# Bias rows by matmul, a new order of frequency groups and an earlier halving in a Fourier block kernel

## The chip, the core and the metric

The kernel runs on one core of a Trainium2 chip. The metric is the device time of one execution in microseconds (us). Below, PE is TensorE, DVE is VectorE, ACT is ScalarE, POOL is GpSimd, and SP is the engine that issues the DMAs. SBUF is the on-chip memory of 128 partitions, PSUM the eight banks that PE writes. fp32r is a form of fp32 that PE multiplies in one instruction where fp32 takes two.

## The reference

For an image batch x of shape 4 x 128 x 128 x 768 the reference computes, with eight blocks of 96 channels:

```python
xf = rfft2(x, axes=(1, 2), norm='ortho')          # 128 x 65 complex frequencies
o1r = relu(xr @ w1[0] - xi @ w1[1] + b1[0])       # block by block, 96 x 96
o1i = relu(xi @ w1[0] + xr @ w1[1] + b1[1])
o2r = o1r @ w2[0] - o1i @ w2[1] + b2[0]
o2i = o1i @ w2[0] + o1r @ w2[1] + b2[1]
o = softshrink(o2, 0.01)
out = irfft2(o, s=(128, 128), axes=(1, 2), norm='ortho') + x
```

## The kernel before

One image with one block of channels is a unit; there are 32. Two buffers of x alternate (par 0 and 1). All transforms are matmuls with constant matrices (`mats`, `iw_high`, `iw_low`). The loop of each engine holds four units in its body, and runs seven times; one unit stands ahead of it for most engines and three or four behind.

PE's order in a unit is: `layers`, the first two groups of stage A of the next unit, `inverse` (stages E and F), the other 22 groups of stage A, and `late` (stage F of the last two chunks). Stage A (L759) transforms four image rows a group along the width. ACT (L504, L505) and DVE (L623 to L627) copy its results into `spectrum`. Each group has a PSUM bank: banks 2 and 3 for the first two, then 4, 7, 5, 6 in turn (`bank_a`). Stage F writes banks 0, 1 and 7 in turn, and DVE adds its result to x (L690, L694), which increments `f_added`. Chunk 20 uses bank 7.

`layers` goes over 17 groups of four frequencies (`GROUPS`). Group 2, called `REAL`, holds frequencies 0 and 64, and fills half of a full group; so group 2 has half of the matmuls. For each group stage B (L777 with `whole`, L789 with `halved`) applies w1, DVE copies the result (L652 in group 1, else L654), stage C (L806) transforms along the height, ACT (L531, L534) and DVE (L667) apply bias and relu, stage D (L821, L831) applies w2. Ahead of D, DVE seeds the PSUM banks with b2 (L677, `seeded`), so that D's matmuls accumulate on it. ACT (L525) and DVE (L662) apply the softshrink. ACT gathers `whole` and `halved` from `spectrum` (L475 to L497), one group ahead. In the first eight groups DVE also unfolds the finished x of the unit before (L596 to L602), and in the next six it negates parts of the weights of the next unit (`prepare_step`, L610 and L614).

The hand-over from stage A to the layers is shared. DVE gathers the outer part of group 0 while stage A still runs (L634 to L637), and the inner part behind its last copies (L641, which increments `early_gathered`, then L642 and L643, which increments `first_halved`); ACT gathers the rest of it (L483). Stage B of group 0 waits for `early_gathered` and for L483. DVE's two late additions follow L643.

POOL does two things. `halve` (L454) multiplies a third of the unit's x by 0.5 in one instruction of 128 x 3072 elements, in place. `fold` (L437 to L446) prepares the next x in that buffer once its DMAs have landed. SP stores and loads x in four pieces a unit, and loads the weights (`load_w`, L373) behind the stores of the first piece.

Of the kernel before, what the change touches and what calls it, by code (L numbers as in the profile page):

```python
# [7 lines left out]
F32 = mybir.dt.float32  # L8
F32R = mybir.dt.float32r
# [12 lines left out]

GROUPS = [(1, 2, 3, 4), (5, 6, 7, 8), (0, None, HALF, None)] + [tuple(range(k, k + 4)) for k in range(9, HALF - 3, 4)]
GROUPS += [(HALF - 3, HALF - 2, HALF - 1, None)]
NS = len(GROUPS)
REAL = 2


PITCH = SIZE + 4
# [128 lines left out]
def fourier_mlp(nc, x, w1, b1, w2, b2, dft, out):  # L160
    with ExitStack() as ctx:
        def sb(name, shape, dtype=F32):
            return ctx.enter_context(nc.sbuf_tensor(name, shape, dtype))
# [39 lines left out]
        b1t = [sb(f"b1t{i}", [SIZE, 3]) for i in range(2)]  # L203


        b2_rows = [sb(f"b2_rows{i}", [SIZE, 2, BLOCK]) for i in range(2)]
        psum = ctx.enter_context(nc.psum_tensor("psum", [SIZE, 8, 512], F32))

# [7 lines left out]
        AHEAD = 2  # L216

        def bank_a(at):

            return bank(2 + at if at < AHEAD else (4, 7, 5, 6)[(at - AHEAD) % 4])  # L220

        def banks_b(s):

# [1 line left out]

        def bank_b(s, k):

            if s == 1:
                return bank_d(s)[:, 2 * k:2 * k + 2]
            return bank(banks_b(s) + k // 2)[:, (k % 2) * 2 * BLOCK:(k % 2 + 1) * 2 * BLOCK]  # L230

        def both_b(s, i=None):
            if s == 1:

                return psum[:, banks_b(s):banks_b(s) + 2, 4 * i * SIZE // 2:4 * (i + 1) * SIZE // 2].rearrange(
                    "p y (r n) -> p y r n", r=2)[:, :, :, 0:BLOCK]
            return psum[:, banks_b(s):banks_b(s) + 2, 0:4 * BLOCK].rearrange("p y (i o) -> p i y o", i=2)


# [39 lines left out]
        x_folded = [sem(f"x_folded{i}") for i in range(2)]  # L279
        x_stored = [[sem(f"x_stored{i}_{p}") for p in range(NP)] for i in range(2)]  # L280
        w_loaded = [sem(f"w_loaded{i}") for i in range(2)]
        W_LOADS = 7 + 3 * len(SEGMENTS) + 1
        W_SIGNS = 2 + len(NEGATED)
        mats_loaded, iw_loaded = sem("mats_loaded"), sem("iw_loaded")
        iw_split = sem("iw_split")
# [7 lines left out]
        b_done, b_copied = sem("b_done"), sem("b_copied")  # L293
        c_done, relu_done = sem("c_done"), sem("relu_done")
        d_done, excess_done, shrunk = sem("d_done"), sem("excess_done"), sem("shrunk")
        seeded = sem("seeded")
        flip_done, flip_copied = sem("flip_done"), sem("flip_copied")
        e_done, high_copied, low_copied = sem("e_done"), sem("high_copied"), sem("low_copied")
        f_done, f_added, f_late_added = sem("f_done"), sem("f_added"), sem("f_late_added")
# [64 lines left out]
        def _(sp):  # L364
# [4 lines left out]
            def load_w(m, par):  # L369
                blk = (m % PER_IMAGE) * 2 + par  # L370

                def put(dst, src):
                    sp.dma_start(dst, src).then_inc(w_loaded[par], 16)  # L373

                put(w1_whole[par][0:BLOCK], w1[:, blk].rearrange("r i o -> i r o"))
                for t, lo, rows in ((w1_whole, BLOCK, slice(HALF, BLOCK)), (w1_halved, 0, slice(0, HALF)),
                                    (w1_halved, HALF, slice(0, HALF))):
                    for half in range(2):
                        put(t[par][lo:lo + rows.stop - rows.start, half], w1[half ^ 1, blk, rows])
                for (tile, lo, hi, r, c), col in zip(SEGMENTS, W2_COLUMNS):  # L380
                    rows = slice(c, c + hi - lo)
                    for half in range(2):

                        put(w2t[par][lo:hi, col + half * BLOCK:col + (half + 1) * BLOCK], w2[half ^ r, blk, rows])
                    with nc.allow_non_contiguous_dma(reason="a bias on each partition"):
                        put(b1t[par][lo:hi, tile:tile + 1], b1[r, blk, rows].unsqueeze(1))
                put(b2_rows[par][:, :, :], b2[:, blk].partition_broadcast(SIZE))

            def store_piece(m, par, p):
                sp.wait_ge(unfolded, (m * 2 + par) * NP + (p + 1))  # L390
# [31 lines left out]
        def _(pool):  # L422
# [25 lines left out]

            def halve(n, par):


                part = xs[par][:, :, BLOCK:]
                pool.wait_ge(first_halved, n + 1)
                pool.tensor_tensor(part, part, half[:, :].unsqueeze(2).broadcast_to([SIZE, TILE_ROWS, THIRD]),  # L454
                                   ALU.mult).then_inc(x_halved, 1)

# [103 lines left out]
        @block.vector  # L560
        def _(dve):
            dve.memset(over[:, :], -LAMBDA).then_inc(padding_set, 1)
            iw = excess[:, :, :].rearrange("p a b -> p (a b)")[:, 0:2 * SIZE].rearrange("p (a b) -> p a b", a=2)
            dve.wait_ge(iw_loaded, 16)
            dve.tensor_copy(iw_high[:, :, :], iw).then_inc(iw_split, 1)
# [37 lines left out]

            def prepare_step(m, par, k):

                if k == 0:
                    dve.wait_ge(w_loaded[par], (m + 1) * W_LOADS * 16)
                if k < 2:
                    part = (w1_whole[par][BLOCK:SIZE, 0], w1_halved[par][:, 0])[k]
                    dve.tensor_scalar(part, part, -1.0, None, ALU.mult).then_inc(w_negated, 1)  # L610
                else:
                    lo, hi, col = NEGATED[k - 2]
                    part = w2t[par][lo:hi, col:col + BLOCK]
                    dve.tensor_scalar(part, part, -1.0, None, ALU.mult).then_inc(w_negated, 1)  # L614

            def forward(n):
                dve.memset(U[0:BLOCK, 0:HALF + 1, SIZE + 2:SIZE + 4], 0.0).then_inc(u_zeroed, 1)
# [26 lines left out]
            def layers(m, par, n, first, last):  # L644
                for s in range(NS + 2):
                    if s < NS:
                        k = pairs(s)
                        dve.wait_ge(b_done, n * NS + (s + 1))
                        if s == 1:
                            for i in range(2):  # L650
                                flat = mixed[s % 2][:, i].rearrange("p y (r o) -> p y r o", r=2)
                                copied = dve.tensor_copy(flat, both_b(s, i))  # L652
                        else:
                            copied = dve.tensor_copy(mixed[s % 2][:, 0:k], both_b(s)[:, 0:k])  # L654
                        copied.then_inc(b_copied, 1)
                    for stage in ("sums", "tiles") if s < NS else ("tiles", "sums"):
                        if stage == "sums" and s >= 2:
                            t, rows = s - 2, rows_d(s - 2)
# [5 lines left out]
                        if stage == "tiles" and 1 <= s <= NS:  # L664
# [1 line left out]
                            dve.wait_ge(c_done, n * NS + (t + 1))  # L666
                            dve.tensor_scalar(middle[t % 2][:, 0:pairs(t)], middle_c[:, 0:pairs(t)], b1t[par][:, 1:2], 0.0,  # L667
                                              ALU.add, ALU.max).then_inc(middle_done, 1)
                    if s < NS:


                        k = rows_d(s) // 2
                        if s == 1:
                            dve.wait_ge(b_copied, n * NS + 2)
                        elif s >= 2:
                            dve.wait_ge(shrunk, n * NS + (s - 1))
                        dve.tensor_copy(bank_d(s).rearrange("p (k r) c -> p k r c", r=2)[:, 0:k],  # L677
                                        b2_rows[par][:, :, :].unsqueeze(1).broadcast_to([SIZE, k, 2, BLOCK])).then_inc(seeded, 1)

                    if s < 2 * NP and not first:  # L680
                        unfold_step(n - 1, 1 - par, s)

                    if 2 * NP <= s < 2 * NP + W_SIGNS and not last:
                        prepare_step(m + par, 1 - par, s - 2 * NP)
            def add(par, n, q):

# [31 lines left out]
                layers(m, par, n, False, last)  # L718


            for k in range(W_SIGNS):
                prepare_step(0, 0, k)
            forward(0)
            layers(0, 0, 0, True, False)
# [12 lines left out]
        def _(pe):  # L737
# [3 lines left out]
            def stage_a(m, par, n, first, end, end_of=None):  # L741
                for at, g in list(enumerate(A_ORDER))[first:end]:
                    if at % (NA // NP) == 0:
                        pe.wait_ge(x_folded[par], m * NFOLD + 2 * (at // (NA // NP) + 1))
                    if at >= AHEAD + 4:

                        if at % 2 == 0:
                            pe.wait_ge(act_copied, n * len(A_ACT) + (at // 2 - 1))
                        else:
                            pe.wait_ge(dve_copied, n * len(A_DVE) + (at // 2 - 1))  # L750
                    elif end_of is not None and at == AHEAD + 1:

                        pe.wait_ge(f_added, end_of * NF + (NF - 1))
                    elif end_of is not None and at >= AHEAD:

                        pe.wait_ge(low_copied, end_of * NQ + (NQ - 2 if at == AHEAD else NQ + at - AHEAD - 3))
                    for i, j in enumerate(group_rows(*g)):

                        last = pe.matmul(bank_a(at)[:, i * SIZE:(i + 1) * SIZE], xs[par][:, j, :],  # L759
                                         mat(FW_EVEN if g[0] < NP else FW_ODD), start=i == 0, stop=True, skip_group_check=True)  # L760
# [52 lines left out]
                return w2t[par][rows, tile * 2 * BLOCK:(tile + 1) * 2 * BLOCK].rearrange("p (r c) -> p r c", r=2)  # L813

            def stage_d_outer(par, n, s):
                pe.wait_ge(relu_done, n * (2 * NS) + (2 * s + 1))
                pe.wait_ge(seeded, n * NS + (s + 1))
                for k in columns(s):
                    if k == 2:
                        pe.wait_ge(relu_done, n * (2 * NS) + (2 * s + 2))  # L820
# [78 lines left out]

            pe.wait_ge(iw_split, 2)  # L900
            pe.wait_ge(mats_loaded, 16)
            pe.wait_ge(padding_set, 1)
# [26 lines left out]
```

## Time and profile before

| | us |
|---|---|
| median of 3 runs (lowest, highest) | 5115.13 (5112.94, 5115.37) |
| the profiled execution's own time | 5115.37 |
| its span from first to last instruction | 5113.6 |
| PE matmuls busy | 4987.4 |
| DVE busy | 3817.9 |
| ACT busy | 2996.2 |
| POOL busy | 1435.3 |

The mean granted clock of TensorE is 0.993 of full speed. Busy times are unions of the times of instructions; PE's matmuls are pipelined, so their single durations overlap. A unit takes about 157 us.

### The profile page before, as it was taken

Reading aid. Unit: us, or ns where it says so; the run is one execution under the profiler, and the core shown is the slowest. Engines: PE = TensorE matmul, PEld = TensorE weight load, DVE = VectorE, ACT = ScalarE, POOL = GpSimd, SP = SyncE. Lnnn points to the kernel's source line nnn. Section 1 sums busy time; section 2 is a strip of 40 time slices with the busy share of each in tenths; the row PEclk is TensorE's granted clock in tenths of the full one; section 3 lists DMA queues with packets and bytes.
Section 4 is the critical chain, followed back from the end, with each engine's and each line's share of the span. In section 5 each row is a group of like instructions: output and inputs, shape, how many; then the busy total and the mean of one; then the engine's idle time right before and its main releaser. Section 6 shows DMA issues by size and latency. Waiting matters only on the chain.

```text
span 5113.6 us, 113221 instructions
## 1 busy us (share of the span) xinstructions
PE 4987.4 (98%) x40000; PEld 4673.5 (91%) x40000; DVE 3817.9 (75%) x6159; ACT 2996.2 (59%) x5409; POOL 1435.3 (28%) x905
## 2 busy tenths in 40 slices
PE   6999999999999999999999999999999999999997
PEld 5999999999999999999999999999999999999996
DVE  5777777777777777777778777787777777777875
ACT  4555655556655566555566555665556655556653
POOL 3033222333223332133331233312333222333220
PEclk8999999999999999999999999999999999999998
DMA  5044432344323444234443234432344422444322
GB/s 113 16 90 105 105 69 54 88 105 105 85 51 87 93 104 103 53 70 90 105 105 71 61 79 105 105 84 63 76 92 105 101 59 66 90 105 104 79 65 61
DMA packets 1699718, 430.29 MB, mean 84 GB/s; under 512 B 1698848, under 2 KB 1698976, under 8 KB 1699104
## 3 DMA queue, kind: packets, MB, share of 16 engines
q1 hardware_dynamic: 1699104, 422.42, 37.7%
q8 instruction: 346, 5.67, 0.5%
q14 instruction: 268, 2.20, 0.1%
HBM read 220.84 MB, written 201.33 MB: 83 GB/s over the span
## 4 chain that ended last, share of the span: by engine, by line
PE 92%; DVE 6%; issue 1%; SPq 1%; ACT 0%; DMA 0%; DVEq 0%; ACTq 0%
PE psum L806 14%; PE psum L759 13%; PE psum L848 13%; PE psum L777 13%; PE psum L821 13%; PE psum L831 8%; PE psum L789 6%; PE psum L858 3%; PE psum L859 3%; PE psum L860 3%; DVE psum L677 1%; DVE x L602 1%; DVE x L597 1%; DVE mixed L654 1%; DVE x L596 1%
## 5 line engine op out<-in xcount | busy, mean ns | idle before, releaser
L654 DVE COPY mixed<-psum 128x768 f32<-128x768 f32 (+1 forms) x512 | 477.3, 932 | 742.4 <-PE psum L789 742.4
L542 ACT ACTIVATE sums_high<-psum 128x512 fp32r<-128x512 f32 x768 | 459.7, 599 | 729.6 <-PE psum L848 729.6
L806 PEld LDWEIGHTS psum<-mats,mixed 128*128 128x128 f32 x6272 | 744.0, 191 | 121.2 <-issue 113.0
L806 PE MATMUL psum<-mats,mixed 128*128 128x128 f32 x6272 | 841.8, 283 | 0.0
L777 PE MATMUL psum<-w_whole,whole 128*128 128x192 f32 x4160 | 783.5, 330 | 40.4 <-DVE mixed L654 14.5
L821 PE MATMUL psum<-w2t,hidden 128*128 128x192 f32 x4160 | 771.7, 328 | 0.0
L759 PE MATMUL psum<-mats,x 128*128 128x128 f32 x6144 | 704.4, 276 | 44.0 <-DVE spectrum L627 28.3
L848 PE MATMUL psum<-mats,spectrum 128*128 128x128 f32 x6144 | 743.7, 275 | 1.8 <-DVE spectrum L662 1.7
L759 PEld LDWEIGHTS psum<-mats,x 128*128 128x128 f32 x6144 | 695.5, 193 | 51.4 <-DVE spectrum L627 28.5
L777 PEld LDWEIGHTS psum<-w_whole,whole 128*128 128x128 f32 x4160 | 672.3, 197 | 64.7 <-issue 32.6
L848 PEld LDWEIGHTS psum<-mats,spectrum 128*128 128x128 f32 x6144 | 714.6, 192 | 2.7 <-DVE spectrum L662 1.9
L700 DVE TENSOR_TENSOR sums_low<-psum,sums_high 128x512 fp32r<-128x512 f32 x768 | 531.1, 692 | 246.5 <-ACT sums_high L542 246.3
L821 PEld LDWEIGHTS psum<-w2t,hidden 128*128 128x128 f32 x4160 | 685.9, 190 | 13.5 <-issue 7.2
L525 ACT ACTIVATE excess<-psum,over 128x768 f32<-128x768 f32 (+1 forms) x544 | 481.7, 886 | 352.8 <-PE psum L831 350.5
L531 ACT ACTIVATE hidden<-psum,b1t 128x256 f32<-128x256 f32 (+1 forms) x544 | 254.6, 468 | 689.0 <-PE psum L806 689.0
L454 POOL TENSOR_TENSOR x<-x,half 128x3072 f32<-128x3072 f32 x32 | 169.9, 5308 | 1731.5 <-DVE halved L643 1731.5
L662 DVE SCALAR_TENSOR_TENSOR spectrum<-psum,excess 128x768 f32<-128x768 f32 (+1 forms) x512 | 480.7, 939 | 117.4 <-ACT excess L525 113.0
L677 DVE COPY psum<-b_rows 128x768 f32<-128x768 f32 (+1 forms) x544 | 504.1, 927 | 0.0
L831 PE MATMUL psum<-w2t,middle 64*128 64x192 f32 x4160 | 490.3, 350 | 4.9 <-DVE middle L667 4.4
L858 PE MATMUL psum<-sums_high,iw_high 128*128 128x260 f32 (+1 forms) x1536 | 461.8, 301 | 0.0
L831 PEld LDWEIGHTS psum<-w2t,middle 64*128 64x128 f32 x4160 | 330.0, 186 | 129.0 <-issue 116.8
L446 POOL TENSOR_TENSOR x<-x,doubled 128x640 f32<-128x640 f32 (+1 forms) x248 | 442.7, 1785 | 17.0
(76 smaller groups left out, 7498.2 us busy)
## 6 DMA issues: line engine op xcount, KB each, us to landing
x<-x SPq DMA_DIRECT2D x736, 192.0 KB, 2.9
out<-x SPq DMA_DIRECT2D x736, 192.0 KB, 2.6
x<-x SPq DMA_DIRECT2D x736, 64.0 KB, 2.7
out<-x SPq DMA_DIRECT2D x736, 64.0 KB, 2.3
x<-x SPq DMA_DIRECT2D x32, 144.0 KB, 2.8
w2t<-L_conv_w SPq DMA_DIRECT2D x128, 36.0 KB, 1.8
out<-x SPq DMA_DIRECT2D x32, 144.0 KB, 2.3
x<-x SPq DMA_DIRECT2D x64, 48.0 KB, 2.3
```

What stands on the lines that cost most here:

```text
L525: act.activation(excess[:, :, 0:rows_d(t)], parts_d(t), ACT.Relu, bias=over[:, 0:1]).then_inc(excess_done, 1)
L654: copied = dve.tensor_copy(mixed[s % 2][:, 0:k], both_b(s)[:, 0:k])
L662: dve.scalar_tensor_tensor(dst, parts_d(t), LAMBDA, excess[:, :, 0:rows], op0=ALU.add, op1=ALU.min).then_inc(shrunk, 1)
L677: dve.tensor_copy(bank_d(s).rearrange("p (k r) c -> p k r c", r=2)[:, 0:k], b2_rows[par][:, :, :].unsqueeze(1).broadcast_to([SIZE, k, 2, B ...
L700: dve.tensor_tensor(sums_low[:, q % RING], bank_e(q), sums_high[:, q % RING], ALU.subtract).then_inc(low_copied, 1)
L759: last = pe.matmul(bank_a(at)[:, i * SIZE:(i + 1) * SIZE], xs[par][:, j, :], mat(FW_EVEN if g[0] < NP else FW_ODD), start=i == 0, stop=Tru ...
L777: pe.matmul(bank_b(s, k), whole[s % 2][:, k // 2, :, k % 2], w1_whole[par][:, :, :].rearrange("p r o -> p (r o)"), start=k % 2 == 0, stop= ...
L806: last = pe.matmul(out[tile], flat[:, tile * SIZE:(tile + 1) * SIZE], mat(FH), start=True, stop=True)
L821: pe.matmul(sums_d(s, k), hidden[s % 2][:, k // 2, k % 2], w2_tile(par, slice(0, SIZE), 2 * (k // 2)), start=False, stop=False, skip_group ...
L831: last = pe.matmul(sums_d(s, i + 2 * y), middle[s % 2][rows, i], w2_tile(par, rows, 1), start=False, stop=True, skip_group_check=True)
L848: last = pe.matmul(bank_e(q)[:, :, i], U[:, q * CHUNK + i, 4:], mat(IH_FIRST if q * CHUNK < THIRD else IH), start=True, stop=True)
L858: pe.matmul(out, iw_high[:, j], high, start=True, stop=False)
```

## The change

- The real group moves from place 2 to place 1 (`REAL = 1`), and frequencies 5 to 8 from place 1 to place 2.
- For groups 0 and 1 PE writes b2 into the banks with two fp32r matmuls of 384 columns each, from `picks` (two rows of ones) and `b2_parts` (b2 split into a high part in row 0 and the rest in row 32). DVE seeds only groups 2 to 16. Three DVE steps a unit make the split (`prepare_step`, now nine steps, up to group 16), and `load_w` issues two more DMAs.
- Group 1's stage B has the same layout in its banks as the other groups, and one copy.
- POOL's `halve` waits for `a_done` of the unit's last group of stage A and not for `first_halved`.
- Stage A's banks from its third group on are 7, 4, 5, 6 in turn; the third group waits for `f_added`, the fourth for nothing. Each matmul of a group has the start flag, where before only the first had.

```diff
-GROUPS = [(1, 2, 3, 4), (5, 6, 7, 8), (0, None, HALF, None)] + [tuple(range(k, k + 4)) for k in range(9, HALF - 3, 4)]
+GROUPS = [(1, 2, 3, 4), (0, None, HALF, None)] + [tuple(range(k, k + 4)) for k in range(5, HALF - 3, 4)]
-REAL = 2
+REAL = 1
...
+        LOW_ROW = 32
+        b2t = [sb(f"b2t{i}", [LOW_ROW + 1, 2 * BLOCK]) for i in range(2)]
+        b2_high = sb("b2_high", [LOW_ROW + 1, 2 * BLOCK], F32R)
+        b2_parts = sb("b2_parts", [SIZE, 2 * BLOCK], F32R)
+        picks = sb("picks", [SIZE, SIZE], F32R)
...
-            return bank(2 + at if at < AHEAD else (4, 7, 5, 6)[(at - AHEAD) % 4])
+            return bank(2 + at if at < AHEAD else 4 + (at + 1) % 4)
...
+                for row in (0, LOW_ROW):
+                    put(b2t[par][row:row + 1, :].rearrange("p (r c) -> p r c", r=2), b2[:, blk].unsqueeze(0))
...
                 part = xs[par][:, :, BLOCK:]
-                pool.wait_ge(first_halved, n + 1)
+                pool.wait_ge(a_done, n * NA + NA)
...
+                elif k == W_SIGNS:
+                    dve.tensor_copy(b2_parts[0:1, :], b2t[par][0:1, :]).then_inc(b2_split, 1)
+                elif k == W_SIGNS + 1:
+                    dve.tensor_copy(b2_high[LOW_ROW:, :], b2t[par][LOW_ROW:, :]).then_inc(b2_split, 1)
+                else:
+                    dve.wait_ge(b2_split, n * 3 + 2)
+                    dve.tensor_tensor(b2_parts[LOW_ROW:LOW_ROW + 1, :], b2t[par][LOW_ROW:, :], b2_high[LOW_ROW:, :],
+                                      ALU.subtract).then_inc(b2_split, 1)
...
-                        if s == 1:
-                            for i in range(2):
-                                flat = mixed[s % 2][:, i].rearrange("p y (r o) -> p y r o", r=2)
-                                copied = dve.tensor_copy(flat, both_b(s, i))
-                        else:
-                            copied = dve.tensor_copy(mixed[s % 2][:, 0:k], both_b(s)[:, 0:k])
-                        copied.then_inc(b_copied, 1)
+                        dve.tensor_copy(mixed[s % 2][:, 0:k], both_b(s)[:, 0:k]).then_inc(b_copied, 1)
...
-                    elif end_of is not None and at == AHEAD + 1:
+                    elif end_of is not None and at == AHEAD:
 
                         pe.wait_ge(f_added, end_of * NF + (NF - 1))
-                    elif end_of is not None and at >= AHEAD:
-
-                        pe.wait_ge(low_copied, end_of * NQ + (NQ - 2 if at == AHEAD else NQ + at - AHEAD - 3))
+                    elif end_of is not None and at > AHEAD + 1:
+
+                        pe.wait_ge(low_copied, end_of * NQ + (NQ + at - AHEAD - 3))
...
             def stage_d_outer(par, n, s):
+                if s == 0:
+                    pe.wait_ge(b2_split, n * 3 + 3)
                 pe.wait_ge(relu_done, n * (2 * NS) + (2 * s + 1))
-                pe.wait_ge(seeded, n * NS + (s + 1))
+                if s >= 2:
+                    pe.wait_ge(seeded, n * (NS - 2) + (s - 1))
+                else:
+                    bias = b2_parts[:, :].rearrange("p (r c) -> p r c", r=2).unsqueeze(1).broadcast_to([SIZE, 2, 2, BLOCK])
+                    for y in range(2):
+                        pe.matmul(bank_d(s)[:, 4 * y:4 * y + 4].rearrange("p (k r) c -> p k r c", r=2), picks[:, :], bias,
+                                  start=True, stop=False, skip_group_check=True)
```

## Rows read from the trace of the kernel before

**Rows 1.** The page, shares of the chain that ended last, by engine.

```profile
PE 92%; DVE 6%; issue 1%; SPq 1%; ACT 0%; DMA 0%; DVEq 0%; ACTq 0%
```

**Rows 2.** The chain in order of time, two units: start us, us, what.

```profile
2454.34 1.54 PE psum L806 x12
2455.87 1.31 PE psum L777 x8
2457.18 1.30 PE psum L821 x8
2458.48 0.85 PE psum L831 x8
2459.33 0.65 PE psum L789 x8
...
2591.28 1.54 PE psum L806 x12
...
2611.94 1.53 PE psum L806 x12
```

**Rows 3.** Timeline of an ordinary hand-over: start us, us, engine, line, what [idle before].

```profile
2426.28 0.69 DVE L626 COPY spectrum<-psum 96x512 f32<-96x512 f32 x1 [0.58 <-PE psum L759]
...
2427.71 0.22 DVE L641 COPY whole<-spectrum 32x132 f32<-32x132 f32 x1
...
2427.96 0.21 DVE L642 COPY halved<-spectrum 64x66 f32<-64x66 f32 x1
...
2428.08 1.58 PE L777 MATMUL psum<-w_whole,whole 128*128 128x192 f32 x8 [0.42 <-ACT whole L483]
...
2428.48 5.31 POOL L454 TENSOR_TENSOR x<-x,half 128x3072 f32<-128x3072 f32 x1 [52.03 <-DVE halved L643]
...
2432.30 1.54 DVE L596 TENSOR_TENSOR x<-x 128x32 f32<-128x32 f32 x1
```

**Rows 4.** Timeline of a hand-over at a loop jump.

```profile
2583.03 0.28 PE L859 MATMUL psum<-sums_low,iw_high 128*128 128x260 f32 x1
...
2583.11 0.69 DVE L626 COPY spectrum<-psum 96x512 f32<-96x512 f32 x1 [0.58 <-PE psum L759]
2583.15 0.28 PE L860 MATMUL psum<-sums_high,iw_low 128*128 128x260 f32 x1
...
2586.49 1.57 PE L777 MATMUL psum<-w_whole,whole 128*128 128x192 f32 x8 [1.99 <-ACT whole L495]
...
2590.69 0.18 DVE L596 TENSOR_TENSOR x<-x 128x32 f32<-128x32 f32 x1
```

**Rows 5.** The view of waits: who waited <- for whom: us in total, times, longest.

```profile
PE psum L777 <- ACT whole L495: 12.6, 6, 2.2
...
PEld psum L759 <- POOL x L446: 0.7, 3, 0.2
```

**Rows 6.** L614: the line in the whole trace (ns min/median/max), then beside POOL.

```profile
L614 DVE TENSOR_SCALAR w2t<-w2t x128: 191/488/1865, 48.5 to 4859.9; 32x96 f32<-32x96 f32 x64, 64x96 f32<-64x96 f32 x64
...
2502.78 0.62 DVE L614 TENSOR_SCALAR w2t<-w2t 64x96 f32<-64x96 f32 x1
...
2501.51 1.82 POOL L446 TENSOR_TENSOR x<-x,doubled 128x768 f32<-128x768 f32 x1
```

**Rows 7.** Timeline where stage A follows stage F.

```profile
2406.39 5.78 PE L759 MATMUL psum<-mats,x 128*128 128x128 f32 x50
...
2406.88 0.28 DVE L694 TENSOR_TENSOR x<-x,psum 128x128 f32<-128x128 f32 x1
```

**Rows 8.** The hand-over at 3843: two chain pieces, and a slice (PEclk behind POOL).

```profile
3843.32 1.58 PE psum L777 x8
...
3849.69 1.53 PE psum L806 x12
...
3845.00:3846.00 1.00, 1.00 (x8) 0.98 (x8) 0.00 (x0) 0.00 (x0) 1.00 (x1) 0.50 0.00 0
```

**Rows 9.** Timeline of DVE, group 16 of the same unit.

```profile
2516.13 0.96 DVE L654 COPY mixed<-psum 128x768 f32<-128x768 f32 x1 [2.22 <-PE psum L789]
```

More of the change, by code:

```diff
@@ L226, in bank_b, with both_b @@
         def bank_b(s, k):
-            if s == 1:
-                return bank_d(s)[:, 2 * k:2 * k + 2]
             return bank(banks_b(s) + k // 2)[:, (k % 2) * 2 * BLOCK:(k % 2 + 1) * 2 * BLOCK]
[L232 to L236, printed above, removed]
+        def both_b(s):
             return psum[:, banks_b(s):banks_b(s) + 2, 0:4 * BLOCK].rearrange("p y (i o) -> p i y o", i=2)
@@ L281, in fourier_mlp @@
         w_loaded = [sem(f"w_loaded{i}") for i in range(2)]
-        W_LOADS = 7 + 3 * len(SEGMENTS) + 1
+        W_LOADS = 7 + 3 * len(SEGMENTS) + 3
         W_SIGNS = 2 + len(NEGATED)
@@ L295, in fourier_mlp @@
         d_done, excess_done, shrunk = sem("d_done"), sem("excess_done"), sem("shrunk")
-        seeded = sem("seeded")
+        b2_split, seeded = sem("b2_split"), sem("seeded")
         flip_done, flip_copied = sem("flip_done"), sem("flip_copied")
@@ L562, in _ @@
             dve.memset(over[:, :], -LAMBDA).then_inc(padding_set, 1)
+            dve.memset(b2_parts[:, :].bitcast(F32), 0.0).then_inc(padding_set, 1)
+            dve.memset(picks[:, :].bitcast(F32), 0.0).then_inc(padding_set, 1)
+            dve.wait_ge(padding_set, 3)
+            for row in (0, LOW_ROW):
+                dve.memset(picks[row:row + 1, :].bitcast(F32), 1.0).then_inc(padding_set, 1)
             iw = excess[:, :, :].rearrange("p a b -> p (a b)")[:, 0:2 * SIZE].rearrange("p (a b) -> p a b", a=2)
@@ L604, in prepare_step @@
             def prepare_step(m, par, k):
+                n = m * 2 + par
                 if k == 0:
@@ L610, in prepare_step @@
                     dve.tensor_scalar(part, part, -1.0, None, ALU.mult).then_inc(w_negated, 1)
-                else:
+                elif k < W_SIGNS:
                     lo, hi, col = NEGATED[k - 2]
@@ L614, in prepare_step @@
                     dve.tensor_scalar(part, part, -1.0, None, ALU.mult).then_inc(w_negated, 1)
+                elif k == W_SIGNS:
[6 more added lines that the diff above has]
+                                      ALU.subtract).then_inc(b2_split, 1)
+            PREPARE = W_SIGNS + 3
             def forward(n):
@@ L648, in layers @@
                         dve.wait_ge(b_done, n * NS + (s + 1))
-                        if s == 1:
-                            for i in range(2):
-                                flat = mixed[s % 2][:, i].rearrange("p y (r o) -> p y r o", r=2)
-                                copied = dve.tensor_copy(flat, both_b(s, i))
-                        else:
-                            copied = dve.tensor_copy(mixed[s % 2][:, 0:k], both_b(s)[:, 0:k])
-                        copied.then_inc(b_copied, 1)
+                        dve.tensor_copy(mixed[s % 2][:, 0:k], both_b(s)[:, 0:k]).then_inc(b_copied, 1)
                     for stage in ("sums", "tiles") if s < NS else ("tiles", "sums"):
@@ L668, in layers @@
                                               ALU.add, ALU.max).then_inc(middle_done, 1)
-                    if s < NS:
+                    if 2 <= s < NS:
                         k = rows_d(s) // 2
[L673 to L676, printed above, removed]
+                        dve.wait_ge(shrunk, n * NS + (s - 1))
                         dve.tensor_copy(bank_d(s).rearrange("p (k r) c -> p k r c", r=2)[:, 0:k],
@@ L681, in layers @@
                         unfold_step(n - 1, 1 - par, s)
-                    if 2 * NP <= s < 2 * NP + W_SIGNS and not last:
+                    if 2 * NP <= s < 2 * NP + PREPARE and not last:
                         prepare_step(m + par, 1 - par, s - 2 * NP)
@@ L718, in body @@
                 layers(m, par, n, False, last)
-            for k in range(W_SIGNS):
+            for k in range(PREPARE):
                 prepare_step(0, 0, k)
@@ L750, in stage_a @@
                             pe.wait_ge(dve_copied, n * len(A_DVE) + (at // 2 - 1))
-                    elif end_of is not None and at == AHEAD + 1:
+                    elif end_of is not None and at == AHEAD:
                         pe.wait_ge(f_added, end_of * NF + (NF - 1))
-                    elif end_of is not None and at >= AHEAD:
-                        pe.wait_ge(low_copied, end_of * NQ + (NQ - 2 if at == AHEAD else NQ + at - AHEAD - 3))
+                    elif end_of is not None and at > AHEAD + 1:
+                        pe.wait_ge(low_copied, end_of * NQ + (NQ + at - AHEAD - 3))
                     for i, j in enumerate(group_rows(*g)):
                         last = pe.matmul(bank_a(at)[:, i * SIZE:(i + 1) * SIZE], xs[par][:, j, :],
-                                         mat(FW_EVEN if g[0] < NP else FW_ODD), start=i == 0, stop=True, skip_group_check=True)
+                                         mat(FW_EVEN if g[0] < NP else FW_ODD), start=True, stop=True)
                         if j == MIDDLE:
@@ L901, in _ @@
             pe.wait_ge(mats_loaded, 16)
-            pe.wait_ge(padding_set, 1)
+            pe.wait_ge(padding_set, 5)
             stage_a(0, 0, 0, 0, NA)
```

## The prediction

> **What bounds the kernel now.** I read the page's busy shares first, then the chain that ended last, then that chain in order of time over two units, then the timeline where one unit hands over to the next. The page shows the chain on TensorE (PE) for 92% of the span and on VectorE (DVE) for 6% [rows 1]. So a microsecond added to PE's order costs a microsecond, and what is taken from DVE counts only where PE waits for DVE. In the steady part of the layers a group of four frequencies costs PE 5.65 us (1.31 + 1.30 + 0.85 + 0.65 + 1.54) with no gap [rows 2]. The gaps lie where stage A ends and the layers begin.
>
> There are two kinds of hand-over. In the ordinary one, stage B of group 0 starts at 2428.08, released by ScalarE's L483 after a gap of 0.42 us [rows 3]. Where the loop jumps, PE's first layer matmul comes after a gap of 2 us, at 2586.49 [rows 4]. The view of waits has 6 of these [rows 5], and there are 32 units, 31 of which follow another. From stage B of group 0 to stage C of group 4 PE takes 26.26 us in the ordinary unit (2428.08 to 2454.34) and 25.45 us in the other (2586.49 to 2611.94), for 23.69 us of matmul pieces (5 full B at 1.31 + 0.65, one half as large; D of 3 full groups at 1.30 + 0.85 and one half; C 3 x 1.54 + 0.77) [rows 2]. The difference of 0.8 us is L596: 32 columns that take 0.18 us in one unit and 1.54 in the other, where they end 0.05 us after GpSimd's (POOL's) halving L454 has ended [rows 3, 4].
>
> **Step 1: the halving is released by a_done (the largest term).** It waited for L643, behind DVE's last gather copies; now it waits for the last matmul of stage A. L626 shows that moment: it starts on it at 2426.28. L454 followed its releaser by 0.07 us, so it starts at about 2426.31 and, at 5.31 us, ends at 2431.62. DVE is then still at L626 and L627 and reaches the gather copy L641 at 2427.71 [rows 3]. L641 increments early_gathered, for which PE's first layer matmul waits; behind it on DVE are L642, L643, the two late additions and the copy L654.
>
> Does L454 hold L641? L596 was held by it until its end. A DVE instruction with a single SBUF input was held too: L614 takes 0.19 us at best, but when it starts at 2502.78 beside POOL's L446 (2501.51 to 2503.33) it ends at 2503.40 [rows 6]. L641 reads and writes SBUF alone, 132 elements in 0.22 us, while L642 needs 0.21 for 66: beyond what an instruction costs at its start, L641 moves about two elements where L642 moves one, like L614 (96 in 0.19) [rows 3, 6]. So it behaves like those that were held. The bounds are 0 and a hold to the end of L454; I take the hold. The Trainium skill (SBUF — State Buffer, Who interferes with whom) has a rule that speaks against this change: a VectorE instruction that uses both its port pairs and a GpSimd instruction exclude each other for the whole of whichever starts first. By that rule the term is the same; by the same section, an instruction with one SBUF input outside those modes would run free, which is rival 2.
>
> L641 then ends 0.07 us after L454, at 2431.69, and PE starts at 2431.74 in place of 2428.08: +3.66 us. At a loop jump L626 starts at 2583.11, so L454 ends at 2588.45 and PE starts at 2588.57 in place of 2586.49: +2.08, the jump lying beside the hold [rows 4]. The first unit is counted as an ordinary one here.
>
> **Step 2: the front of the layers.** DVE loses the seeds of groups 0 and 1 and one of the two copies L652, and L596 is no longer held [rows 3, 4]. PE gains four bias matmuls of 384 fp32r columns. None is in the trace; the nearest rows are those of stage F, 256 fp32r columns every 0.115 us [rows 4], so 0.17 each and 0.69 us a unit. The upper bound is the cost of fp32 columns, 192 in two instructions or 0.33 us [rows 2], so 0.65 each and 2.6 us a unit; the lower is nothing, beneath a wait. Their weights load beside the matmuls before. Laid out again: 23.69 of pieces, 0.69 of bias, 0.48 for the first B (1.57 + 0.87 against 1.31 + 0.65), 0.1 ahead of the first C, 0.5 for B of group 3, which waits for L654 of group 2 behind a C that the real group has halved, and 0.1 of switching: 25.6 us. That is 0.66 less than in the ordinary unit, 0.15 more than in the other. The unfold steps then fit between the copies. The smaller gather of group 1 costs ScalarE the same four instructions, which lie under B and C.
>
> **Step 3: the bank order of stage A.** The third group of stage A went to bank 4, free by then, and the fourth to bank 7, which waits for the addition of chunk 20. Now the third goes to bank 7. Stage F ends and A goes on at 2406.39; L694 of chunk 20 ends at 2406.88 + 0.28 = 2407.16 [rows 7]. PE waits to 2407.22: +0.83 us. Before, the third group's 8 instructions (0.92 us at 5.78/50 each) covered that. Everything in A follows at full rate, so nothing gives it back; 31 units. The bounds are 0 and 0.92. The start flag on each matmul changes no count and costs nothing.
>
> **Step 4: TensorE's clock.** PE's gap at the hand-over grows from 0.4 to 4.2 us. After a gap of 2.2 us the granted clock fell from 2.4 to 1.2 GHz in 2 of the 6 loop jumps, and B to C then took 6.37 us (3843.32 to 3849.69) in place of 4.79 (2586.49 to 2591.28): +1.58. The low stretch is seen in the slice from 3845 to 3846 [rows 2, 8]. Ordinary gaps of 0.4 us never did it. I expect the fall after nearly each gap of 4.2 us. Part of the low stretch may lie in the gap, so I take 1.3 us, between 0 and the row's 1.6.
>
> **Step 5: what hides.** Three more prepare steps a unit on DVE, in groups 14 to 16: 192 elements in one partition, some 0.25 us, up to 1.87 if POOL's fold holds them (L614's worst) [rows 6]. DVE idles 2.2 us ahead of L654 there [rows 9], which covers them; bare they would cost up to 5 us a unit. The two loads of b2 more in SP's queue stand between two pieces of stores; what waits behind them is POOL's fold, and PE waited 0.7 us in all for the fold [rows 5]. Only at the start are they bare: the loads and three DVE operations of 0.25, taken at 1.5 us once.
>
> **The sum.** 25 ordinary units x (3.66 - 0.66 + 0.83 + 1.3 = 5.13) = 128.3. Six jumps x (2.08 + 0.15 + 0.83 + 1.3 = 4.36) = 26.2, less 2 x 1.58 that was there before = 23.0. First unit 3.66 + 0.1 + 1.3, start 1.5: 6.6. Together 157.9 us on 5115.4, the profiled execution's own time (span 5113.6, median of the runs 5115.1): 5273 us, +3.1%.
>
> **Rivals.** *1, the clock holds.* Steps 1 to 3 as above and no fall beyond the two of before: 5115.4 + 157.9 - 32 x 1.3 + 3.2 = 5235. For it: four of six gaps of 2.2 us did nothing. Against it: these gaps are twice as long. Chance 0.2. *2, L641 is not held.* Then the hand-over stays where it was, and -0.66 x 25 + 0.15 x 6 + 0.83 x 31 + 1.6 = +11.7: 5127, slower by 0.23%, about the 0.2% that this kernel's runs can tell from no change. For it: no copy of this kind overlaps POOL in the trace. Chance 0.11. *3, the relief of DVE reaches PE whole.* L641 runs free, and the front packs to its pieces, 23.69 + 0.69 = 24.4 us: -1.88 x 25 - 1.07 x 6 + 25.7 + 1.6 = -26: 5089, faster. It ends on the faster side of 0.2% once the front gains over 1.5 us in an ordinary unit. Against it: L614 and L596, and the latencies at the first group. Chance 0.06. *4, the bias matmuls run at the fp32 price*: 1.9 us x 32 = 61 more, 5334. Against it: stage F. Chance 0.05. Forecast: 0.58.
>
> **Range and chances.** The forecast with its bounds (clock 0.9 to 1.6 us, bias, bank wait 0.5 to 0.92) spans some 5245 to 5295. With rival 1 and part of 4: 5215 to 5310, which leaves out rivals 2, 3 and half of 4. Slower 0.88, same 0.06, faster 0.06.
>
> **What would show it.** L454 starting 0.1 us after stage A's last matmul; L641 at about 4 us in place of 0.22, ending just after L454, and PE's first L777 behind it; L596 at 0.18 in all units; a PE wait of 0.8 us for L694 behind stage F; stretches of lower PEclk at each hand-over; two matmuls of 384 columns, 0.17 us apart, ahead of D of groups 0 and 1. I am wrong if L641 still takes 0.22 us, or if the start of A does not wait.

## The result, and the profile after

The changed kernel takes 5332.3 us (median; 5329.2 to 5332.9), the kernel before 5114.1 on the same chip: a ratio of 1.0425, 95% interval 1.0407 to 1.0444. That is slower by 4.25%, where 3.1% was forecast, and it lies above the range of 5215 to 5310. The profiled execution took 5331.8 us, 216.4 more than that of before, with a mean granted clock of 0.974 in place of 0.993. Of the line numbers, L641 is now L659, L596 is L603, L454 is L456, L777 is L785, L806 is L814, L694 is L702.

The hand-over of the changed kernel, as timeline (start us, us, engine, line, what, idle before), answers to [rows 3]:

```profile
2529.07 0.69 DVE L644 COPY spectrum<-psum 96x512 f32<-96x512 f32 x1 [0.58 <-PE psum L767]
...
2529.11 5.31 POOL L456 TENSOR_TENSOR x<-x,half 128x3072 f32<-128x3072 f32 x1 [52.14 <-PE psum L767]
...
2530.49 4.01 DVE L659 COPY whole<-spectrum 32x132 f32<-32x132 f32 x1
...
2534.53 0.21 DVE L660 COPY halved<-spectrum 64x66 f32<-64x66 f32 x1
...
2534.64 2.92 PE L785 MATMUL psum<-w_whole,whole 128*128 128x192 f32 x8 [4.19 <-DVE whole L659]
...
2540.06 0.18 DVE L603 TENSOR_TENSOR x<-x 128x32 f32<-128x32 f32 x1
```

POOL's halving starts 0.04 us behind L644 and ends at 2534.42; the copy L659, 0.22 us before, takes 4.01 and ends 0.08 us later; PE starts on it. L603 is free. Over the whole trace the line of L659 and the view of waits show that this is every unit, jumps included:

```profile
L659 DVE COPY whole<-spectrum x32: 3940/4005/4009, 73.0 to 5152.0; 32x132 f32<-32x132 f32 x32
...
PE psum L785 <- DVE whole L659: 136.3, 32, 5.7
...
PE psum L767 <- DVE x L702: 20.4, 31, 0.7
```

The last line is the bank wait, 31 times, none of which was there before. It is seen in place, where [rows 7] showed stage A going on at once:

```profile
2508.77 0.28 DVE L702 TENSOR_TENSOR x<-x,psum 128x128 f32<-128x128 f32 x1
...
2509.11 3.06 PE L767 MATMUL psum<-mats,x 128*128 128x128 f32 x25 [0.66 <-DVE x L702]
```

The front of the layers, as the chain in order of time (start us, us, what), answers to [rows 2]:

```profile
2534.64 2.92 PE psum L785 x8
2537.56 1.58 PE psum L797 x8
2539.14 1.40 PE psum L785 x4
2540.54 0.54 PE psum L797 x4
2541.08 1.53 PE psum L814 x12
...
2543.92 0.34 PE psum L832 x2
...
2563.23 1.53 PE psum L814 x12
```

The first stage B takes 2.92 us where a full one takes 1.57 behind a gap, and the first C comes 6.44 us after it. The two bias matmuls (L832) take 0.34 us together. What lengthens the first pieces stands in the view by stretches; its figures are busy us and count of PE, PEld, DVE, ACT and POOL, then PEclk, the granted clock:

```profile
2530.00:2532.00 2.00, 0.45 (x4) 0.25 (x3) 1.97 (x2) 1.53 (x4) 2.00 (x1) 1.00 0.00 0
2532.00:2534.00 2.00, 0.00 (x0) 0.00 (x0) 2.00 (x1) 0.88 (x3) 2.00 (x1) 0.85 0.00 0
...
2535.00:2536.00 1.00, 1.00 (x4) 1.00 (x4) 0.99 (x3) 0.00 (x0) 0.00 (x0) 0.50 0.00 0
...
2540.00:2541.00 1.00, 1.00 (x7) 0.52 (x5) 1.00 (x3) 0.98 (x2) 0.00 (x0) 0.89 0.00 0
```

The clock falls from 2.4 to 1.2 GHz at about 2533.4, 3 us after PE's last matmul and before it has work again, and rises at 2540.2. So it is low for 6.8 us, 5.6 of them with PE at work, and 1.2 in the gap. The same stretch stands at all 32 hand-overs, 163.8 us apart, as the units are.

Where the 216.4 us lie, from the starts of the pieces of all units in both profiled executions (sums over 32 units; the clock's part is the time from the first B to the first C, 6.37 us at most hand-overs by the starts of the instructions, less the 3.75 that e1 below has there without a fall, less the two falls of before):

| step | forecast | measured |
|---|---|---|
| hold of the gather copy | 107.6 | 110.4 |
| order of groups and bias matmuls | -15.5 | -2.8 |
| bank order of stage A | 25.7 | 27.6 |
| TensorE's clock | 38.4 | 80 |
| start | 1.5 | 1.9 |
| sum | 157.7 | 217.1 |

The measured terms are 0.7 us above the 216.4; the rest of the units became shorter by that much in all.

### The profile page after: what moved, and what is told of

It is laid out like the page before. It is cut to its first block, busy times and chain, and to the rows that moved or that the text cites. A ratio compares the mean times of both kernels' runs of the same rounds, so it can differ in the third digit from the quotient of the medians.

```text
span 5330.0 us, 113601 instructions
## 1 busy us (share of the span) xinstructions
PE 5083.8 (95%) x40128; PEld 4762.6 (89%) x40128; DVE 3936.7 (74%) x6163; ACT 2992.3 (56%) x5409; POOL 1434.2 (27%) x905
## 4 chain that ended last, share of the span: by engine, by line
PE 93%; DVE 5%; issue 1%; SPq 1%; ACT 0%; DMA 0%; DVEq 0%
PE psum L814 14%; PE psum L785 14%; PE psum L767 13%; PE psum L864 13%; PE psum L837 13%; PE psum L847 8%; PE psum L797 7%; PE psum L874 3%; PE psum L875 3%; PE psum L876 3%; DVE whole L659 2%; DVE mixed L667 1%; SPq L368 1%; DVE spectrum L645 0%; DVE sums_low L708 0%
## 5 line engine op out<-in xcount | busy, mean ns | idle before, releaser
L667 DVE COPY mixed<-psum 128x768 f32<-128x768 f32 (+1 forms) x544 | 508.0, 934 | 833.5 <-PE psum L797 833.5
L785 PE MATMUL psum<-w_whole,whole 128*128 128x192 f32 x4160 | 839.4, 347 | 144.6 <-DVE whole L659 136.3
L785 PEld LDWEIGHTS psum<-w_whole,whole 128*128 128x128 f32 x4160 | 723.1, 208 | 170.6 <-issue 169.1
L814 PEld LDWEIGHTS psum<-mats,mixed 128*128 128x128 f32 x6272 | 744.0, 191 | 121.3 <-issue 113.0
L814 PE MATMUL psum<-mats,mixed 128*128 128x128 f32 x6272 | 841.8, 283 | 0.0
L767 PEld LDWEIGHTS psum<-mats,x 128*128 128x128 f32 x6144 | 695.8, 193 | 78.1 <-DVE spectrum L645 28.7
L456 POOL TENSOR_TENSOR x<-x,half 128x3072 f32<-128x3072 f32 x32 | 169.8, 5307 | 1759.6 <-PE psum L767 1759.6
L797 PE MATMUL psum<-w_halved,halved 64*128 64x192 f32 x4160 | 463.9, 339 | 0.0
L440 POOL TENSOR_TENSOR x<-x 128x192 f32<-128x192 f32 x31 | 15.7, 508 | 1626.2 <-DMA x<-x 1626.2
L685 DVE COPY psum<-b_rows 128x768 f32<-128x768 f32 (+1 forms) x480 | 450.0, 937 | 0.0
```

The lines of the kernel that those rows point to most:

```text
L667: dve.tensor_copy(mixed[s % 2][:, 0:k], both_b(s)[:, 0:k]).then_inc(b_copied, 1)
L785: pe.matmul(bank_b(s, k), whole[s % 2][:, k // 2, :, k % 2], w1_whole[par][:, :, :].rearrange("p r o -> p (r o)"), start=k % 2 == 0, stop= ...
L797: last = pe.matmul(bank_b(s, i + 2 * y), halved[s % 2][rows, :, i], w1_halved[par][rows, :, :].rearrange("p r o -> p (r o)"), start=False, ...
L814: last = pe.matmul(out[tile], flat[:, tile * SIZE:(tile + 1) * SIZE], mat(FH), start=True, stop=True)
```

## The experiments

Each ratio is against the kernel before on the same chip, whose median was 5110 to 5111 us in these runs and 5114.1 beside the changed kernel. So the difference of a run's median and that of the changed kernel is good to some 3 us.

**e1_late_halving.** The changed kernel with one wait as before.

```diff
-                pool.wait_ge(a_done, n * NA + NA)
+                pool.wait_ge(first_halved, n + 1)
```

> The changed kernel, with POOL's halving released by first_halved again. Theory (the halving holds DVE's gather copy, and the gap that follows lowers TensorE's clock): the copy takes 0.22 us again, stage A's last matmul to stage B of group 0 takes 2.1 us and not 5.9, no low clock at the hand-overs, and what is left is 0.83 us of bank wait and about 0 to 0.6 us of front a unit: 5130 to 5160 us. Rival (the bias matmuls and the new order of groups are what costs, the halving is harmless): above 5280 us.

Measured 5139.9 us, ratio 1.0054 (1.0037 to 1.0070), 28.7 us above the kernel before on its chip. One wait carries some 190 of the 218 us. It starts the front at full clock, so it gives the price of the front alone. The chain in order of time:

```profile
2439.37 1.58 PE psum L785 x8
...
2441.81 0.86 PE psum L785 x4
2442.66 0.53 PE psum L797 x4
2443.20 1.53 PE psum L814 x12
...
2465.36 1.54 PE psum L814 x12
```

The first B to the first C takes 3.83 us (3.75 by the starts of the instructions), where the terms of step 2 give 3.52 (2.44 + 0.98 + 0.1); from there to C of group 4 it takes 22.16, where they give 22.0.

**e2_only_early_halving.** The kernel before with the opposite edit, the halving on `a_done`.

> The kernel before, with the halving released by a_done as the one edit. Theory: 3.8 us of hold and 2.6 us of low clock a unit, less 0.8 us for the unfold step that is no longer held, less at loop jumps: 5275 to 5295 us. Rival (the release costs only together with the other edits): under 5150 us.

Measured 5271.5, ratio 1.0313 (1.0296 to 1.0330). The wait costs 160 us by itself. Its copy and its first unfold step, each line over the trace (ns min/median/max):

```profile
L641 DVE COPY whole<-spectrum x32: 3934/4004/4007, 72.6 to 5092.5; 32x132 f32<-32x132 f32 x32
...
L596 DVE TENSOR_TENSOR x<-x x32: 179/180/193, 245.3 to 5236.8; 128x32 f32<-128x32 f32 x32
```

The hold is the same. The result lies 4 us under the expectation: the clock's loss varied from 1.4 to 2.9 us between units and averaged 2.1, not 2.6. The gap is 4.2 us in front of all but the first, and yet the clock was low for 6.8 us at 14 hand-overs and for 3.4 us at 18.

**e3_filled_gap.** The changed kernel with work in PE's gap.

```diff
                     pe.wait_ge(f_added, n * NF)
+                    for _ in range(17):
+                        pe.matmul(bank(0, SIZE, SIZE), mats[:, 0:SIZE], mats[:, 0:SIZE], start=True, stop=True)
                     pe.wait_ge(early_gathered, (n + 1) * 3)
```

> The changed kernel, with 17 matmuls of constants into a free bank (3.7 us, their result is overwritten) while PE waits for the held copy. Theory (clock): the copy is held as before, but TensorE's clock does not fall, so stage B to stage C of group 0 takes 3.8 us and not 6.4: 32 x 2.6 = 83 us less, about 5250 us. Rival (the longer front of 6.4 us comes from the bias matmuls, the order or DVE being late): 5330 us, unchanged.

Measured 5257.7, ratio 1.0286 (1.0268 to 1.0303): 75 us less by useless work. Timeline of PE, and the clock in the stretches around it:

```profile
2494.22 3.96 PE L780 MATMUL psum<-mats 128*128 128x128 f32 x34
2498.58 1.57 PE L788 MATMUL psum<-w_whole,whole 128*128 128x192 f32 x8 [0.40 <-DVE whole L660]
2500.08 0.93 PE L800 MATMUL psum<-w_halved,halved 64*128 64x192 f32 x8
2500.94 0.93 PE L788 MATMUL psum<-w_whole,whole 128*128 128x192 f32 x4
...
2502.33 1.60 PE L817 MATMUL psum<-mats,mixed 128*128 128x128 f32 x12
...
2498.00:2503.00 5.00, 4.60 (x32) 3.55 (x31) 4.23 (x10) 1.90 (x4) 0.36 (x1) 1.00 0.00 0
```

PE waits for the held copy as before, its clock stays at full speed (but for one fall, behind a loop jump), and B to C takes 3.75 us. It fell 8 us short of the 83 expected because at loop jumps the filler can only start behind the jump, and PE reaches the first B 1.2 us and more too late there. So the gap's idle time lowers the clock, and the low clock, not the order or the bias matmuls, makes the long front.

**e4_two_odd_copies.** The changed kernel with the held copy split.

```diff
-                dve.tensor_copy(whole[0][BLOCK:SIZE, :, slice(*INNER)], parts[HALF:BLOCK, 1]).then_inc(early_gathered, 1)
+                dve.tensor_copy(whole[0][BLOCK:SIZE, 0, slice(*INNER)], parts[HALF:BLOCK, 1, 0])
+                dve.tensor_copy(whole[0][BLOCK:SIZE, 1, slice(*INNER)], parts[HALF:BLOCK, 1, 1]).then_inc(early_gathered, 1)
```

> The changed kernel, with the held gather copy (2 x 33 x 2 elements a partition) split into two copies of 33 x 2. Theory (only a copy that moves two elements at a time, through both port pairs, is held; one whose outer count is odd moves one): both run free beside the halving, 0.21 us each, the hand-over takes 2.3 us, the clock stays up, and the loop jumps show again: 5130 to 5150 us. Rival (every copy of DVE from SBUF to SBUF is held by the halving): 5330 us or more.

Measured 5141.0, ratio 1.0058 (1.0041 to 1.0075). The two lines over the trace:

```profile
L659 DVE COPY whole<-spectrum x32: 215/215/216, 71.3 to 4966.8; 32x66 f32<-32x66 f32 x32
...
L660 DVE COPY whole<-spectrum x32: 204/204/215, 71.4 to 4966.9; 32x66 f32<-32x66 f32 x32
```

They run beside the halving at 0.2 us each, in all 32 units, though they move the same elements between the same tiles. The two copies of 33 x 2 elements behind them, L661 and L662, run beside it too (0.21 and 0.22 us). What was held was the form of the instruction: 132 elements in 0.22 us against 66 in 0.21. That an instruction is short does not free it: L596 of the kernel before, with 32 elements, was held [rows 3]. The Trainium skill (VectorE: DVE Perf Modes, Mode 2×_2P) says that in that mode the two read ports each stream one half of the copy, cut along its outermost dimension, and asks for "outermost non-unit dim even (or odd and equal for src and dst)". With 2 outermost the trace agrees: 132 elements take about the time of 66. With 33 outermost in the source, a copy took as long for 66 elements as the one with 2 takes for 132, and was free; the 66 elements of their destination lie side by side, and whether they count there as 33 pairs or as one row of 66, no run here settles.

**e5_old_banks.** The changed kernel with `(4, 7, 5, 6)` and the waits that belong to it.

> The changed kernel, with stage A's banks from the third group on in the old order 4, 7, 5, 6 and the waits that belong to it (each matmul keeps its start flag). Theory: the last stage E to stage A takes 3.19 us and not 4.02, nothing gives it back, 31 x 0.83 = 26 us less: 5300 to 5312 us. Rival (the wait only moves to another place, as the hold and the clock set the unit's length): 5325 to 5335 us.

Measured 5287.1, ratio 1.0346 (1.0329 to 1.0363), 45 us less than the changed kernel and not 26. The wait is gone: from the last stage E to stage A it is 3.19 us again, 0.83 less, and stage A is 0.06 shorter: 27.6 us. Most of the rest, 16 us, is the clock: its loss now varies from 1.3 to 2.9 us between units and averages 2.1. Here both theories fell short, and e9 and e10 were made for it.

**e6_before_early_odd.** The kernel before with the early release and the split copy.

> The kernel before, with the halving released by a_done and the gather copy split in two of 33 x 2: nothing is held. Theory: 0.1 us more at the hand-over, 0.8 us less in the ordinary units as the first unfold step is no longer held, so 5090 to 5100 us. Rival (the held unfold step cost nothing, PE waits for other things there): 5113 us.

Measured 5098.6, ratio 0.9976 (0.9967 to 0.9986). Its first unfold step takes 0.18 us in all units:

```profile
L596 DVE TENSOR_TENSOR x<-x x32: 180/183/193, 232.7 to 5061.4; 128x32 f32<-128x32 f32 x32
```

The early release is worth having once nothing that leads to PE is held by it.

**e7_order_without_bias_matmuls.** As e6, with the new order of groups, and b2 by DVE in all groups.

```diff
-REAL = 2
+REAL = 1
...
-                            for i in range(2):
+                            for i in range(k):
```

> As e6_before_early_odd, with the real group at place 1, and b2 still seeded by DVE in all groups, no bias matmuls. Theory (the bias matmuls cost PE 0.64 us a unit, the order gains 1 us ahead of the first stage C): stage B of group 0 to stage C of group 0 takes 3.75 us, from there to stage C of group 4 about 21.5, 5085 to 5095 us. Rival (the matmuls bought something: with the seeds back DVE is late and PE waits for it in groups 0 to 2): 5100 to 5120 us.

Measured 5092.7, ratio 0.9962 (0.9948 to 0.9976), the fastest kernel of the study; its interval touches that of e6, 0.9976 being the end of the one and the middle of the other. From the first B to the first C it takes 3.75 us (4.72 in e6), from there to C of group 4 21.46 (20.66 in e6). So the order gains 1 us ahead of the first C and gives 0.8 back behind it: the matmuls of a full group that no longer stand ahead of that C stand behind it. With the seeds back on DVE, PE waits for none of them.

**e8_half_filled_gap.** As e3, with 9 matmuls.

> As e3_filled_gap with 9 matmuls of constants in place of 17, so that PE idles some 2.2 us at each hand-over and not 0.4. Theory 1 (the fall is a matter of chance at this length, as at the loop jumps of the kernel before, 2 of 6): falls at a third of the hand-overs, 1.6 us each, about 5275 us. Theory 2 (any gap over 2 us lowers the clock, the price goes with its length): a fall at each, 1.6 us each, about 5308 us. Theory 3 (gaps of 2.2 us do nothing as a rule): 5258 us.

Measured 5270.3, ratio 1.0312 (1.0295 to 1.0330). Behind the 25 gaps of 2.1 to 2.2 us the clock fell 14 times, more often than at the loop jumps of before, and took 1.57 us each time. It fell behind one loop jump too, for 0.6 us; in all it is 0.7 us a unit. The result is 12.6 us above e3 and not 23, since the shorter filler holds PE up less behind the loop jumps. Two of the gaps, timeline of PE:

```profile
2506.93 1.70 PE L788 MATMUL psum<-w_whole,whole 128*128 128x192 f32 x8 [2.19 <-DVE whole L660]
...
2512.25 1.60 PE L817 MATMUL psum<-mats,mixed 128*128 128x128 f32 x12
...
2669.72 1.57 PE L788 MATMUL psum<-w_whole,whole 128*128 128x192 f32 x8 [0.15 <-DVE whole L660]
...
2673.47 1.60 PE L817 MATMUL psum<-mats,mixed 128*128 128x128 f32 x12
```

B to C takes 5.32 us behind one gap and 3.75 behind the other. The idle figure in brackets counts from the last filler or stage F matmul. So a gap of some 2.2 us may pass or not; behind 4.2 us the fall came each time, in the changed kernel for twice as long.

**e9_unit_0_4_longer and e10_unit_1_1_longer.** The changed kernel with one matmul of stage A run two or five more times a unit.

```diff
                     for i, j in enumerate(group_rows(*g)):
+                        for _ in range(AGAIN if at == 10 and i == 0 and end_of is not None else 0):
+                            pe.matmul(bank_a(at)[:, i * SIZE:(i + 1) * SIZE], xs[par][:, j, :],
+                                      mat(FW_EVEN if g[0] < NP else FW_ODD), start=True, stop=True)
```

> The changed kernel, with one matmul of stage A run two more times a unit (0.44 us of PE work a unit, the result is the same). In the changed kernel the clock's loss is 2.6 us at every hand-over and each unit takes 163.84 us; with the old banks, 0.83 us shorter, the loss varied and averaged 2.1. Theory (units and falls have got in step, the loss gives way to a little more work): the unit stays at 163.84, the loss shrinks to about 2.2 us, 5328 to 5336 us. Rival (the loss is a fixed price of the gap): 14 us more, 5346 us.

> As e9_unit_0_4_longer with five more matmuls, 1.1 us of PE work a unit. Theory (in step): either still 163.84 us a unit with a loss of about 1.5, 5332 us, or out of step with a loss of about 2.1 on the mean, 5350 us. Rival (fixed price): 34 us more, 5366 us.

Measured 5333.6 and 5332.8, ratios 1.0436 (1.0419 to 1.0453) and 1.0434 (1.0417 to 1.0452), against 1.0425 of the changed kernel. More work of 14 and 34 us cost nothing that can be measured. Two neighbouring hand-overs of e10, timeline of PE:

```profile
2372.95 0.68 PE L788 MATMUL psum<-w_whole,whole 128*128 128x192 f32 x1 [4.18 <-DVE whole L660]
...
2536.80 1.00 PE L788 MATMUL psum<-w_whole,whole 128*128 128x192 f32 x2 [4.18 <-DVE whole L660]
```

They stand 163.85 us apart, as in the changed kernel, though stage A takes 20.76 us there and not 19.64. The loss has shrunk by as much: B to C takes 5.24 to 5.37 us at all hand-overs but the first, and not 6.37. The gap has the same 4.2 us, but the clock is low for half as long, as the view by stretches shows behind the first of the two:

```profile
2374.00:2376.00 2.00, 2.00 (x8) 1.56 (x9) 0.74 (x3) 0.00 (x0) 0.00 (x0) 0.50 0.00 0
2376.50:2378.50 2.00, 2.00 (x16) 1.34 (x13) 1.55 (x3) 1.52 (x3) 0.00 (x0) 1.00 0.00 0
```

It is low from 2372.8 to 2376.2, 3.4 us, and so at 31 of 32 hand-overs. In e9 the units take 163.2 to 164.5 us, 163.9 on the mean, with a loss of 2.2 us. Units and falls are in step; of the kernels with these gaps the changed one has the highest mean loss.

**e11_halving_in_two.** The changed kernel with the halving as two POOL instructions of half the elements.

```diff
-                part = xs[par][:, :, BLOCK:]
...
+                for lo in (0, MIDDLE):
+                    part = xs[par][:, lo:lo + MIDDLE, BLOCK:]
```

> The changed kernel, with POOL's halving as two instructions of 128 x 1536 elements (2.7 us each) in place of one of 5.3. Theory (the hold lasts as long as the POOL instruction that was running, and DVE's copy goes in between the two): the copy takes about 1.3 us, the gap of PE 1.5 us, and the clock stays up at most hand-overs: 5332 - 32 x (2.6 + 2.6) plus some 10 for loop jumps, 5165 to 5180 us. Rival (POOL's second instruction goes first, the copy waits for both): 5330 us.

Measured 5169.6, ratio 1.0116 (1.0099 to 1.0133). The copy's line over the trace:

```profile
L660 DVE COPY whole<-spectrum x32: 1376/1445/1450, 72.7 to 4995.0; 32x132 f32<-32x132 f32 x32
```

It goes in between the two, so the hold is that of one POOL instruction.

**e12_change_unheld.** The changed kernel with the split copy and the old banks.

> The changed kernel with the gather copy split (as e4_two_odd_copies) and the old banks of stage A (as e5_old_banks): what stays of the change is the order of groups, the bias matmuls and the early release. Theory (the three costs add up: hold with clock, bank wait, bias matmuls): 5141 - 31 x 0.89 = 5113 us, level with before, and 0.70 us a unit or 22 us over e7_order_without_bias_matmuls, whose one difference is b2 by DVE. Rival (the bias matmuls are hidden once nothing is held): 5095 us or less.

Measured 5113.1, ratio 1.0004 (0.9994 to 1.0013): level with before. It is 20.4 us above e7, from which it differs by the bias matmuls, their three DVE steps and loads. The chain in order of time shows them in PE's order, twice a unit:

```profile
2434.66 0.34 PE psum L833 x2
...
2440.51 0.35 PE psum L833 x2
```

0.69 us x 32 = 22 us, less one fall of the clock that only e7's trace has (1.6), is the difference. The start flags, in which the two kernels also differ, cost nothing: stage A takes 19.57 us in both.

## Why the prediction was wrong

The direction was right, and the hold, the bank wait and the fall of the clock are all in the trace; the size was wrong. The clock's term was taken at half its price, and the front of the layers came out too low.

**Step 1, the hold.** Right in place and price: 110.4 us against 107.6, 3.77 against 3.66 in an ordinary unit. L659 ends 0.08 us after L456, and the jumps lie beside the hold (2.08 us each, as forecast). e2 has it alone, e4 takes it away by the form of the copy, e11 by the length of POOL's instruction. The argument from L641 and L642, two elements against one, is what decided it.

**Step 2, the front.** It forecast -0.66 us in ordinary units and +0.15 in those behind a jump; e1 has 25.9 us for the front, so -0.28 and +0.53. The bias matmuls were right (0.69 forecast, 0.69 measured). The miss is 0.3 us ahead of the first C: the half-sized stage B of group 1 was taken at half of a full one, 0.98 us and 0.1 to the first C, and takes 1.39 in e1 (2441.81 to 2443.20 in the chain). Another 0.1 us lies behind that C. That is 12.7 us of the 58.5 missing.

**Step 3, the bank order.** 0.83 us forecast, 0.83 measured, and 0.06 more in stage A: 27.6 us against 25.7. The 0.06 come from the bank order too, as e5 keeps the start flags and does not have them. Taking it out gave 45 us, for a reason that belongs to step 4.

**Step 4, the clock. This is the step that failed.** It took 1.3 us a hand-over, with the 1.6 of the loop jumps of before [rows 8] as upper bound, and argued that a part of the low stretch would lie in the gap. The fall did come at each hand-over, and in the gap. But the stretch was 6.8 us, not the 3.4 of the falls of before, so the 1.2 us in the gap left 5.6 with PE at work at half the clock: the loss was 2.6 us, 80 us in all and not 38. That is 42 of the 58.5 us missing. The row used as upper bound had one low stretch of 3.4 us, behind a gap half as long. The gap of 28 us at the start of the same trace was not set against it. There, in the view by stretches of the kernel before, PE had work again from 52.5 us on, and the clock was low to 56:

```profile
54.00:56.00 2.00, 2.00 (x11) 2.00 (x11) 1.38 (x2) 0.00 (x0) 0.00 (x0) 0.51 0.81 186
```

By that row a hand-over could lose 1.75 us from a stretch that began in the gap; that it would be 2.6 no row of before showed. e3 shows that it is the clock, and e8 that a gap of 2.2 us costs less (0.7 us a unit). But the length of the gap does not set the price alone: behind the same 4.2 us the clock was low for 6.8 us or for 3.4, and the loss lay between 1.3 and 2.9 us (e2, e5, e9, e10). What sets it as well is the length of the unit (e9, e10). The 2.6 us is thus this kernel's own, and no rule for a gap of 4.2 us.

**Step 5, what hides.** No wait of PE for the new DVE steps or loads appears in the view of waits, as forecast. The start cost 1.9 us where 1.5 was taken, but its size is luck. PE's clock was low at the start in both traces and rose at 58.7 us in place of 56.0, which is worth some 1.4 us. In e1, with the same start and a rise at 56.1, the last matmul of the first stage A starts at 69.72 us, against 69.30 before and 71.18 in the changed kernel: the loads and the DVE steps cost some 0.4.

Of the rivals, the first (the clock holds) is refuted by the trace, the second and third (L641 is not held) by L659, the fourth (bias at the fp32 price) by L832; that its 5334 us lies 2 us from the measured time is chance. The range was too narrow, since its upper end came from a bound that was no bound.

What stays open: why units of this length and the falls of the clock get in step. The runs show that they do, at 163.84 us, for three amounts of work a unit, and that at 162.5 on the mean (e5) they do not.

## What to carry to other kernels

Before a POOL instruction is moved, look at what DVE does in its new place: a short copy ahead of PE that moves two elements at a time waits for the end of the POOL instruction that is running, and a copy of another form, or a shorter POOL instruction, frees it. A gap of TensorE is priced with the slower clock behind it, and a single row gives no upper bound for that: behind one length of gap, 4.2 us, the loss was 1.3 to 2.9 us. Some useless matmuls in the gap can buy more than they cost. Once the clock falls in every round of a loop, edits to other parts no longer add up: 0.83 us less work gave 1.4 us a unit, 1.1 us more work gave nothing, so a step is judged with the falls taken away.

## What the runs showed of the hardware

- A DVE copy of 132 fp32 elements that takes 0.22 us took 4.01 beside a POOL instruction of 5.31 us, and ended 0.08 us after it; cut in two of 66 it took 0.21 and 0.20 in the same place. With the POOL instruction in two of 2.7 us the uncut copy took 1.45 us.
- After PE gaps of 4.2 us the granted clock fell at 32 of 32 hand-overs in five kernels. It was low for 6.8 us at all 32 of the changed kernel and at one of e10, whose units have 1.1 us more work; at the other 31 of e10 it was low for 3.4 us. After gaps of 2.1 to 2.2 us (e8) it fell 14 times of 25, for 3.4 us; after 1.6 to 1.8 us (e11) 0 times of 25; the one gap of 3.1 us (e11) had a fall, the one of 3.7 us (e8) had none; after 0.4 us (e3) at none, and once behind a loop jump.
- Two fp32r matmuls of 384 columns took 0.34 us together, about what one fp32 matmul of 192 columns takes (0.33, two instructions).
- A kernel with a fall in each unit kept its time, 5332 to 5334 us, while its PE work grew by 34 us.
